# Layer 0 attention of a four-layer model: a head's loads waited for in two groups, constant fills moved into the rope stage, output bias and pick matrix moved into the head loop's prologue

**Trace summary.** How to read it: one execution, slowest core, us unless ns; L and a number is a source line. 1 busy time by engine, 2 the same in 40 slices (tenths; PEclk the granted TensorE clock), 3 DMA queues, 4 the chain that set the end, 5 groups by cost and what they waited for, 6 DMA issues and landing times. The chain is left out here.

```text
span 3051.9 us, 64585 instructions
## 1 busy us (share of the span) xinstructions
PE 2484.3 (81%) x21337; PEld 1417.0 (46%) x21338; DVE 1884.2 (62%) x3715; ACT 1386.2 (45%) x2505; POOL 486.6 (16%) x749
## 2 busy tenths in 40 slices
PE   3499999999976996679957689999948983557996
PEld 2133333333344775346535455555524652415774
DVE  5788988888874335378733957767763336833223
ACT  2277777777742333621122357777732322102221
POOL 3122222222210000034300012222214021200000
PEclk8599999999997998879978999999979997757998
DMA  2211111111110000000050010000031110010000
GB/s 71 70 33 31 31 30 33 30 33 31 31 52 28 0 0 0 6 1 0 0 175 28 1 26 17 17 21 17 17 121 38 36 40 16 0 28 0 0 0 28
DMA packets 75128, 86.79 MB, mean 28 GB/s; under 512 B 8898, under 2 KB 49326, under 8 KB 74798
## 3 DMA queue, kind: packets, MB, share of 16 engines
q1 hardware_dynamic: 73006, 81.67, 9.2%
q0 software_dynamic: 2048, 4.20, 0.5%
HBM read 59.37 MB, written 18.09 MB: 25 GB/s over the span
## 5 line engine op out<-in xcount | busy, mean ns | idle before, releaser
L852 DVE TENSOR_REDUCE l0h_negmax<-l0h_s 128x1 f32<-128x1024 f32 x528 | 633.3, 1221 | 102.6 <-PE l0h_s L770 75.6
L839 ACT ACTIVATE l0h_pT<-l0h_s 128x512 f32<-128x512 f32 x1024 | 555.7, 595 | 212.7 <-PE l0h_s L778 211.9
L2116 DVE TENSOR_REDUCE l2a_negmax<-l2a_sc 128x1 f32<-128x1024 f32 x256 | 310.0, 1216 | 136.5 <-PE l2a_sc L2018 136.5
L778 PE MATMUL l0h_s<-l0h_qs,l0h_ks 112*32 112x512 bf16 x4096 | 336.9, 393 | 38.1 <-DMA l0h_qs<-l_query_parts 36.8
L2096 ACT ACTIVATE l2a_pT<-l2a_sc,l2a_negmax 128x1024 f32<-128x1024 f32 x256 | 285.5, 1115 | 113.3 <-DVE l2a_negmax L2116 113.1
L789 PE MATMUL l0h_mix<-l0h_pT,l0h_vs 128*32 128x256 f32 x4096 | 316.4, 385 | 0.0
L2018 PE MATMUL l2a_sc<-l2a_qT,l2a_kT 64*128 64x512 f32 x512 | 256.2, 619 | 1.4 <-ACT l2a_qT L2082 1.4
L2018 PE MATMUL l2a_sc<-l2a_qT,l2a_kX 64*128 64x512 f32 x512 | 254.4, 619 | 0.0
L770 PE MATMUL l0h_s<-l0h_ks,l0h_qs 32*128 32x512 bf16 x1056 | 209.7, 395 | 29.9 <-DMA l0h_qs<-l_query_parts 22.7
L778 PEld LDWEIGHTS l0h_s<-l0h_qs,l0h_ks 112*32 112x32 bf16 x4096 | 101.3, 93 | 214.3 <-ACT l0h_pT L839 115.0
L742 POOL TENSOR_TENSOR l0h_qs<-l0h_diag,l0h_mcut 16x1024 bf16<-16x1024 bf16 x65 | 138.4, 2129 | 340.3 <-DVE l0h_mcut L862 340.3
(11 more groups left out here) (636 smaller groups left out, 3960.8 us busy)
## 6 DMA issues: line engine op xcount, KB each, us to landing
l0h_qs<-l_query_parts SPq DMA_DIRECT2D x402, 32.0 KB
l2a_kX<-l2a_kT SPq DMA_DIRECT2D x64, 128.0 KB, 2.3
l0h_ks<-l_key_parts SPq DMA_DIRECT2D x268, 16.0 KB
l0h_ks<-l_key_parts SPq DMA_DIRECT2D x134, 32.0 KB
l1f_w<-in_L_ffn_e_W SPq DMA_DIRECT2D x1, 4096.0 KB
l1f_wg<-in_L_ffn_e_Wg SPq DMA_DIRECT2D x1, 4096.0 KB
l_query_parts<-l0p_parts SPq DMA_DIRECT2D x8, 384.0 KB, 2.5
l_key_parts<-l0p_parts SPq DMA_DIRECT2D x8, 384.0 KB, 2.4
```

Of the source, the lines that this page charges most:

```text
L778: ins = nc.tensor.matmul(s2[k * V1:(k + 1) * V1, o], ks[0:FULL, r, t * P + k * V1:t * P + (k + 1) * V1], qs[0:FULL, r, o * GW:(o + 1) * GW ...
L839: nc.scalar.activation(pT[:, t % TR, o * GW:(o + 1) * GW], s2[:, o], ACT.Exp, scale=INV).then_inc(exp_done, 1)
L852: nc.vector.tensor_reduce(negmax[:, q, 0, t:t + 1], s1[:, t % 2], AX.X, ALU.max, negate=True).then_inc(max_done, 1)
L2116: nc.vector.tensor_reduce(negmax[:, slot:slot + 1], sc[:, slot], AX.X, ALU.max, negate=True).then_inc(max_done, 1)
```

**Timings so far.**

| | before |
|---|---|
| median of 3 runs | 3049.69 us (3046.77 to 3058.45) |
| profiled execution: own time, span | 3053.69 us, 3051.9 us |
| mean granted TensorE clock | 0.903 |
| busy PE, DVE, ACT, POOL | 81%, 62%, 45%, 16% |
| rope stage (VectorE's six operations) | 16.57 to 30.12 us |
| q and k stage | 50.16 to about 107 us |
| loop's prologue (loads, first products of heads 0 and 1) | 107.48 to 137.71 us |
| 64 heads | 137.71 to about 888 us |
| 340 to 440 us: PE, DVE, ACT busy; granted clock | 95.52, 88.29, 77.12 us; 0.98 |
| GpSimd in the q and k stage: fills of `ks`, `qs`, `less`, `vs`, `diag` | 50.16 to 67.44 us |
| GpSimd in the q and k stage: `pick` | 67.50 to 73.81 us |

**Computes.**

```python
B, S, D, H = (4, 1024, 128, 16)      # layer 0
x1, x2 = x[..., :half], x[..., half:]
xr = concatenate([x1 * cos - x2 * sin, x1 * sin + x2 * cos], axis=-1)
q, k, v = (xr @ Wq + bq), (xr @ Wk + bk), (xr @ Wv + bv)     # per head: 8 columns
scores = q @ k.T / sqrt(8);  attn = softmax(scores);  out = (attn @ v) @ Wo + bo
x = layernorm(x + out)
...
```

**Patch.** GpSimd's fills of `ks`, `qs`, `less`, `vs` and `diag` move from the q and k stage to the rope stage, and those of bf16 tiles are written as float32 words, half as many elements. `pick` and the addition of the bias move from the q and k stage to the prologue of the head loop, between GpSimd's first copy of v and its first use of the maxima. A head's 12 loads are the same and stand in the same order within a head, but count on two semaphores: 8 on `loaded`, 4 on `rest_in`. Head n waits for the 8 of head n + 2 and for the 4 of its own. In the prologue the 8 leading loads of heads 0, 1 and 2 are issued first, then their remaining 4.

```diff
@@ layer0_attn, rope stage @@
+                @block.gpsimd
+                def _(pool):
+                    ch = Chain(pool, filled)
+                    ch.step(nc.gpsimd.memset(ks[M:P].bitcast(F32), ONES))
+                    ch.step(nc.gpsimd.memset(qs[M:P].bitcast(F32), 0.0))
+                    ch.step(nc.gpsimd.memset(ks[LOW].bitcast(F32)[:, :, GW // 2:S // 2], 0.0))
+                    ch.step(nc.gpsimd.memset(ks[HIGH].bitcast(F32)[:, :, 0:GW // 2], 0.0))
+                    ch.step(nc.gpsimd.memset(less[:], 0.0))
...
+                    ch.step(nc.gpsimd.memset(vs[:], 0.0))
+                    ch.step(nc.gpsimd.memset(vs[:, :, :, HD:HD + 1], 1.0))
+                    ch.step(nc.gpsimd.memset(diag[:].bitcast(F32), 0.0))
...
@@ q and k stage @@
-                @block.gpsimd
-                def _(pool):
-                    ch = Chain(pool, filled)
-                    ch.step(nc.gpsimd.memset(ks[M:P], 1.0))
-                    ch.step(nc.gpsimd.memset(qs[M:P], 0.0))
...
-                    ch.step(nc.gpsimd.memset(pick[:], 0.0))
...
-                        nc.gpsimd.tensor_tensor(x3, x3, bo[:].unsqueeze(1).to_broadcast([P, TG, D]), ALU.add).then_inc(bo_added, 1)
-                    pool.wait_ge(bo_added, NG)
@@ head loop, SyncE @@
-            LOADS = 12
+            LEADING, REST = 8, 4
...
+                        sp.dma_start(ks[MID.start:at, r], k_parts[2:3].to_broadcast([2, HD, S])).then_inc(rest_in[r], 16)
+                        sp.dma_start(qs[MID.start:at, r], q_parts[0:2]).then_inc(rest_in[r], 16)
+                        sp.dma_start(ks[at:MID.stop, r], k_parts[0:2]).then_inc(rest_in[r], 16)
+                        sp.dma_start(qs[at:MID.stop, r], q_parts[2:3].to_broadcast([2, HD, S])).then_inc(rest_in[r], 16)
                     for r in range(RING - 1):
-                        load(r, r)
+                        load_leading(r, r)
+                    for r in range(RING - 1):
+                        load_rest(r, r)
...
-                        load(n + (RING - 1), (r + RING - 1) % RING)
+                        load_leading(n + (RING - 1), (r + RING - 1) % RING)
+                        load_rest(n + (RING - 1), (r + RING - 1) % RING)
@@ head loop, GpSimd @@
                     values(0, 0)
                     pool.wait_ge(v_ready, 1)
+                    ch = Chain(pool, picked)
+                    ch.step(nc.gpsimd.memset(pick[:], 0.0))
+                    for k in range(CH):
+                        ch.step(nc.gpsimd.affine_select(out=pick[:, k], in_=pick[:, k], compare_op=ALU.not_equal, fill=1.0, base=-k,
+                                                        pattern=[[-CH, H], [0, HD]], channel_multiplier=1))
+                    pool.wait_ge(bo_loaded, 16)
+                    for g in range(NG):
+                        x3 = keep.x_tok[:, g * GW:(g + 1) * GW].rearrange("p (t d) -> p t d", d=D)
+                        nc.gpsimd.tensor_tensor(x3, x3, bo[:].unsqueeze(1).to_broadcast([P, TG, D]), ALU.add).then_inc(bo_added, 1)
+                    pool.wait_ge(bo_added, NG)
                     double(0, 0)
                     spread(0, 0)
@@ head loop, TensorE @@
                     for r in range(2):
-                        pe.wait_ge(loaded[r], 16 * LOADS)
+                        pe.wait_ge(loaded[r], 16 * LEADING)
...
                         pe.wait_ge(m_spread, n + 1)
-                        pe.wait_ge(loaded[r2], (g + (1 if r < 2 else 2)) * (16 * LOADS))
+                        pe.wait_ge(rest_in[r], (g + 1) * (16 * REST))
+                        pe.wait_ge(loaded[r2], (g + (1 if r < 2 else 2)) * (16 * LEADING))
```

More of the change, by code:

```diff
@@ L1 @@
 import math
+import struct
 from contextlib import ExitStack
@@ L498, in layer0_attn @@
         v_tok, at_tok = c.sb("v_tok", [P, N]), c.sb("at_tok", [P, N])
+        c_h = Core(nc, st, "l0h")
+        qs, ks = c_h.sb("qs", [P, RING, S], BF16), c_h.sb("ks", [P, RING, S], BF16)
+        less = c_h.sb("less", [P, 1])
+        diag = c_h.sb("diag", [P, QT, P], BF16)
+        vs = c_h.sb("vs", [P, 2, QT, V1])
+        filled, picked = c_h.sem("filled"), c_h.sem("picked")
+        CH = S // P
+        wo, bo = c_h.sb("wo", [P, D]), c_h.sb("bo", [P, D])
+        total, pick = c_h.sb("total", [P, B, P]), c_h.sb("pick", [P, CH, H, HD])
+        wo_loaded, bo_loaded, bo_added = c_h.sem("wo_loaded"), c_h.sem("bo_loaded"), c_h.sem("bo_added")
+        total_in, raw_in = [c_h.sem(f"total_in{b}") for b in range(B)], [c_h.sem(f"raw_in{b}") for b in range(B)]
+        ONES = struct.unpack("<f", b"\x80\x3f" * 2)[0]
         with ExitStack() as st2:
@@ L506, in layer0_attn @@
             with nc.Block() as block:
+                @block.gpsimd
[6 more added lines that the diff above has]
+                    ch.step(nc.gpsimd.memset(less[:], 0.0))
+                    d = less[M:FULL]
+                    ch.step(nc.gpsimd.affine_select(out=d, in_=d, compare_op=ALU.is_ge, fill=-1.0, base=QT - 1,
+                                                    pattern=[[0, 1]], channel_multiplier=-1))
+                    ch.step(nc.gpsimd.memset(vs[:], 0.0))
+                    ch.step(nc.gpsimd.memset(vs[:, :, :, HD:HD + 1], 1.0))
+                    ch.step(nc.gpsimd.memset(diag[:].bitcast(F32), 0.0))
+                    d = diag[M:FULL]
+                    for o in (0, QT):
+                        ch.step(nc.gpsimd.affine_select(out=d, in_=d, compare_op=ALU.not_equal, fill=1.0, base=-o,
+                                                        pattern=[[-1, QT], [0, P]], channel_multiplier=1))
                 @block.sync
@@ L531, in layer0_attn @@
         project_tokens(nc, keep, "l0v", rT, a["L0_attn_WvT"], v_tok, bias_dram=a["L0_attn_bv"])
[L534 to L544, removed]
         with ExitStack() as st2:
@@ L655, in layer0_attn @@
             mix = c2.ps("mix", [P, 2, GW])
-            loaded = [c2.sem(f"loaded{r}") for r in range(RING)]
+            loaded, rest_in = [c2.sem(f"loaded{r}") for r in range(RING)], [c2.sem(f"rest_in{r}") for r in range(RING)]
             s1_ready, max_done = c2.sem("s1_ready"), c2.sem("max_done")
@@ L678, in _, with parts_of, load_leading @@
                 def _(sp):
-                    def load(n, r):
+                    def parts_of(n):
                         rows = ds(n % HEADS * HD, HD)
-                        q_parts, k_parts = scratch[0][:, rows], scratch[1][:, rows]
+                        return scratch[0][:, rows], scratch[1][:, rows]
+                    def load_leading(n, r):
+                        q_parts, k_parts = parts_of(n)
                         for group, half in ((LOW, slice(0, GW)), (HIGH, slice(GW, S))):
@@ L688, in load, with load_rest @@
                                 sp.dma_start(qs[at:at + 2 * HD, r], q_parts[0:2]).then_inc(loaded[r], 16)
+                    def load_rest(n, r):
+                        q_parts, k_parts = parts_of(n)
                         at = MID.start + 2 * HD
[L690 to L693, removed]
+                        sp.dma_start(ks[MID.start:at, r], k_parts[2:3].to_broadcast([2, HD, S])).then_inc(rest_in[r], 16)
+                        sp.dma_start(qs[MID.start:at, r], q_parts[0:2]).then_inc(rest_in[r], 16)
+                        sp.dma_start(ks[at:MID.stop, r], k_parts[0:2]).then_inc(rest_in[r], 16)
+                        sp.dma_start(qs[at:MID.stop, r], q_parts[2:3].to_broadcast([2, HD, S])).then_inc(rest_in[r], 16)
                     for r in range(RING - 1):
-                        load(r, r)
+                        load_leading(r, r)
+                    for r in range(RING - 1):
+                        load_rest(r, r)
                     def store(g):
@@ L725, in _ @@
                     for r in range(RING):
-                        sp.wait_ge(loaded[r], 16 * LOADS * (HEADS // RING + (r < RING - 1)))
+                        sp.wait_ge(loaded[r], 16 * LEADING * (HEADS // RING + (r < RING - 1)))
+                        sp.wait_ge(rest_in[r], 16 * REST * (HEADS // RING + (r < RING - 1)))
                 @block.gpsimd
```

**Forecast.** It took TensorE as the head loop's nearest limit and VectorE's cutting, slowed by GpSimd, as the q and k stage's. 3049.7 - 43 - 12 - 2.6 + 1 + 2 = about 2995 us, 8 times in 10 between 2976 and 3022.

**Outcome.** The edit saved 1.7% of the run time.

The changed kernel takes 2997.41 us (median of 4 runs, 2995.95 to 3003.27) against 3054.07 us of the kernel before on the same chip: ratio 0.9826, 95% interval 0.9809 to 0.9842, some 53 us less. The profiled execution spans 2994.2 us against 3051.9.

A forecast was written before the change was run, and what follows sets the result against it.

The forecast's parts named there:

- The loop: Head loop: nearly all of TensorE's 36.8 us of DMA waits at heads' starts goes, plus the clock's gain: -43 us.
- The clock: Head loop: matmuls run at half clock for some us after a wait; ending this gives about 8 of the 43 us.
- The cutting: q and k stage: without GpSimd beside VectorE the first eight steps take 18.2 us instead of 30.3: -12 us.
- The prologue: Ahead of the head loop: the first product needs 8 issues at 0.65 us instead of 12: -2.6 us.
- The +1 for GpSimd: Prologue: GpSimd's moved `pick` and bias fit its idle 21.13 us only barely, counted as +1 us.
- The rope stage: Rope stage: fills overlap VectorE's 13.6 us and some of the slowing beside GpSimd moves here: +2 us.
- The case that the loop's waits stay: Head loop: SyncE's issuing, not the grouping, is the limit; only the stages gain, about 3037 us.
- The way to slower: Waits stay; GpSimd's prologue work and rope-stage fills stretch twofold, eating the stage's 12 us and adding some 14: about 3064 us.

**Why the prediction was right, term by term.**

The prediction said 2995 us (a gain of 55 us, range 2976 to 3022), and 2997.41 us were measured, 53 to 57 us less than before. Each term was read from the stage in which it acts, and each of those that it counted came out within 3 us. That the sum came within 3 us too is partly luck: loop and prologue gained 4.2 us more than forecast, and the stages behind the rope stage lost 1.5 us that the forecast had not counted.

**The loop: said -43 us, measured -45.7.** This is the main cause: TensorE no longer waits for a head's last four loads, only for the eight that it needs at that point. TensorE was the limit there, busy 95 of 100 us, and its only long idle time was the wait for a head's twelfth load (36.8 us in 35 waits). With the two groups of loads alone, and nothing else changed, the kernel took 3006.98 us, ratio 0.9851 (0.9831 to 0.9872), and its loop 703.51 us against 748.90; with GpSimd's work moved and the 12 loads still awaited together it took 3040.29 us, ratio 0.9963 (0.9947 to 0.9978). The two ratios multiply to 0.9815, against 0.9826 for both together. The arithmetic of the deadline closes by the rows of the kernel before (first and twelfth issue of one head's loads, first issue of the next, TensorE's start):

```profile
430.50 0.70 SPq L686 DMA_DIRECT2D l0h_ks<-l_key_parts  x1
...
439.15 0.63 SPq L693 DMA_DIRECT2D l0h_qs<-l_query_parts  x1
...
440.75 0.65 SPq L686 DMA_DIRECT2D l0h_ks<-l_key_parts  x1
...
443.03 1.05 PE L778 MATMUL l0h_s<-l0h_qs,l0h_ks 112*32 112x512 bf16 x8 [1.78 <-DMA l0h_qs<-l_query_parts]
```

The head that starts at 443.03 could have started at 443.03 - 1.78 = 441.25, 0.5 us after SyncE began the next loads. A head without waits lasts 10.9 us (the median distance of first issues in the changed kernel), so from its first issue a head's loads have about 10.9 + 0.5 = 11.4 us. Twelve issues take 9.06 us (median), and TensorE starts 3.4 us after the end of the last (median of the 35 waits): 12.5 us, 1.1 too late, against a mean wait of 36.8 / 35 = 1.05 us. Only 35 of the 64 heads wait, because a wait gives the loads of the next head that much more time: 22 of the 35 waits follow a head without one. With ten loads awaited and two left, ten issues take 7.6 and end at about 11.0: in time, except behind the stores, where the first issue comes 12.3 us after that of the head before instead of 10.9, and then 1.0 too late, against a measured mean of 6.8 / 8 = 0.85 us; that kernel took 3010.19 us, 41 less than before, with its loop 7.1 us longer than the changed kernel's. Eight take 6.05 and end at some 9.4, and behind the stores at 10.8: never late, and no wait is left in the trace. With the four remaining loads issued first, so that the same 8 loads end with the twelfth issue, 23.7 us of waiting came back and the kernel took 3028.19 us.

The time from issue to landing can be set beside the Trainium skill, page "DMA: Bandwidth & Descriptors", section "Anatomy of one DMA — SWDGE (gpsimd) path": it fits a fixed cost of about 2.0 us for each DMA issued by GpSimd, most of it the confirmation that the last byte has landed. These loads of 16 to 32 KB are issued by SyncE, and 2.8 to 3.4 us (medians of the waiting heads) pass between the end of the last awaited issue and TensorE's start; the measured figure is the one to plan with here.

**The clock: said -8 us of the 43, measured -7.6.** The same 9282 matmuls were busy 710.36 us before and 702.73 after. The granted clock rises from 0.98 to 0.99 over the loop and is 1.00 in each stretch of 100 us from 140 to 740 us. After the wait of 1.78 us the next eight matmuls took 1.05 us instead of 0.61: for a while TensorE ran at the lower of the clock's two levels, 1.2 GHz and not 2.4. The kernel before, behind that wait and a little later (the last three numbers are granted clock, DMA share, GB/s):

```profile
443.03:446.40 3.37, 3.37 (x30) 1.20 (x34) 0.89 (x1) 1.42 (x3) 0.00 (x0) 0.50 0.11 31
447.00:450.00 3.00, 3.00 (x43) 1.10 (x41) 2.60 (x3) 2.37 (x6) 0.00 (x0) 1.00 0.11 36
```

That wait had been paid for twice, but most had not. The prediction read one wait; the trace of the kernel before has six such stretches at 0.50 between 143 and 886 us, behind six of the seven longest waits (1.39 to 1.78 us). Behind the seventh, of 1.66 us and ending at 771.16 us, the clock stood at 1.00. In the changed kernel TensorE ran at 0.50 for the first 7.1 us of the loop, as before for the first 4.9, and at 1.00 from there to the loop's end.

**The cutting: said -12, measured -11.9.** With GpSimd gone from the stage the sixteen steps keep 2.29 us each.

**The prologue: said -2.6 + 1, measured -3.1.** Four issues fewer bring the first product from 11.45 to 8.33 us after the first load: 2.6 us by the issues, and 0.5 because TensorE starts 2.96 us after the end of the last awaited issue instead of 3.48. The +1 for GpSimd was not needed: in the q and k stage, beside VectorE's cutting, its bias took 12.20 us; in the prologue, where VectorE first stood idle and then reduced out of PSUM, it took 9.80, and the selects of `pick` 4.20 instead of 5.05. It was done 2.77 us before the maxima were.

**The rope stage: said +2, measured +1.8, and +3.3 with what follows.** The slowing did move there. By the timeline it came with the two affine selects on `diag`, which read and write SBUF, beside VectorE operations with both inputs in SBUF (3.18 and 3.17 us instead of 2.29), and not with the memsets, which only write. GpSimd lost too: a select of 16 x 1 elements took 1.85 us beside such an operation and ended with it, instead of 0.59. The Trainium skill says this in "SBUF — State Buffer", section "SBUF: two separate sides": an operation of VectorE with two SBUF inputs contends for the pair of ports it shares with GpSimd only against a GpSimd operation that reads SBUF, and the loser waits. This trace agrees, by those durations. No run left the selects out. The transposition and the projection of v behind it took 1.5 us more, at a granted clock of 0.85 instead of 0.89 over that stretch (TensorE busy 18.36 us instead of 16.89); the prediction did not have this, and why the clock came up later was not tried.

So the one term left out is 1.5 us in size, and the extra us for GpSimd in the prologue was one too many. The case that the loop's waits stay because SyncE's issuing is the limit whatever is awaited (the prediction put it at about 3037 us; its own terms add up to 3038) did not come about, because issuing 12 loads (9.06 us) fits into a head of 10.9 us: only four of them had no need to stand before the wait. The way to slower needed GpSimd's moved work stretched twofold as well; in the prologue it took less time than before.

**What to carry to other kernels.**

Where an engine waits for a batch of small loads, lay the batch out in time: first issue, number of awaited issues times the distance of two, landing, against the moment when the consumer could start. Issue first what is needed first, give it a semaphore of its own, and the rest can land later for nothing; check the iteration in which stores share the issuing engine, as it has the least slack. When filler work of GpSimd is moved, put it where VectorE reads PSUM rather than two SBUF inputs, or fill with memsets there instead of selects.

**What the hardware showed beyond expectation.**

- With the same 8 loads awaited, but ended by the twelfth issue, TensorE started 2.8 us (median) after the last issue's end; with all 12 awaited in the old order 3.4 us in one profiled execution and 3.2 us in the other. Over all heads, waiting or not, the last awaited load landed a median of 2.6 us, and 3.2 and 3.0 us, after the end of its issue. That is a shift of some 0.4 to 0.6 us, about half of an issue or more (0.77 us apart); its cause is not shown.
- One and the same load, the tenth of a head behind stores, landed 2.3 to 2.5 us after the end of its issue in 7 heads and 2.8 to 3.4 us in 8. TensorE could go on about 2.5 us after that end, so this spread decided which head waited.
- A memset of 32 partitions x 4096 bf16 elements took 3.51 us; the same bytes written as 2048 float32 words took 1.80 us.
- The same eight GpSimd additions took 12.20 us beside VectorE's SBUF work (1.31 to 1.71 us each) and 9.80 us in the prologue (1.26 to 1.27 us each, with VectorE idle or reducing out of PSUM).
